# A graph-network kernel: the max and min scan over gathered edge rows as one VectorE operation on rows and their negatives

## The edit

The row scan keeps one row of 256 values a lane. A gather puts its 128 values straight into the first half of a place in the ring, ScalarE writes their negatives into the second half for four rows at once, and one VectorE operation adds the restart term to the row before and takes the maximum with the place itself, in place. The minimum is then the negative of the second half's maximum. The ring has 6 batches of 4 rows; a gather waits for the store of the batch six before and for one scanned row of the batch after that. The lanes have 344 rows in place of 350, and the plan of rows over slots changes: the last 13 slots carry 33 rows in place of 64, the first eight 24 in place of 16. ScalarE's operation for a batch stands at the top of the slot before the one that scans its first row. In the second stage the merge of the minimum changes its operation; some semaphores are joined, and the general path, which these inputs do not take, is fitted to it.

```diff
-REST = 350
+REST = 344
-WINDOWS = REST // WIN
+BATCH = 4
+NBATCH = REST // BATCH
+LANES_RING = 6
...
-_cost = [1.2 * (_s in SPLIT_SLOT or _s in SQUARE_SLOT) * 3 + 0.8 * (_s in AT_FRONT) + 1.05 * (_s - BACK in AT_FRONT)
+_cost = [1.2 * (_s in SPLIT_SLOT or _s in SQUARE_SLOT) + 0.8 * (_s in AT_FRONT) + 1.05 * (_s - BACK in AT_FRONT)
...
-    _s = min(range(ROWS_TO), key=lambda s: (_cost[s] + 0.52 * ROWS_BEHIND[s] - 0.3 * (s >= 78), s))
+    _s = min(range(ROWS_TO), key=lambda s: (_cost[s] + 0.48 * ROWS_BEHIND[s] + 1.0 * (s >= 78), s))
...
+ROW_SLOT = {_i: _s for _s in range(NSLOT) for _i in SCANNED[_s]}
+TURNED_IN = [[] for _ in range(NSLOT)]
+for _k in range(NBATCH):
+    TURNED_IN[max(ROW_SLOT[_k * BATCH] - 1, 0)].append(_k)
...
 SyncE, main_scan
-                        sp.wait_ge(main.scan_ops, 2 * WIN * (n + 1))
-                        sp.dma_start(hist_rest[:, k * WIN * 2 * F:(k + 1) * WIN * 2 * F],
-                                     histf[:, w * WIN * 2 * F:(w + 1) * WIN * 2 * F])\
-                            .then_inc(main.stored[w], 16)
+                        sp.wait_ge(main.scan_ops, BATCH * (n + 1))
+                        sp.dma_start(hist_rest[:, k * BATCH * 2 * F:(k + 1) * BATCH * 2 * F],
+                                     lanes[:, r].rearrange("p s f -> p (s f)")).then_inc(main.stored[r], 16)
...
 ScalarE
+            def negate(l, k):
+                n = l * NBATCH + k
+                r = n % LANES_RING
+                act.wait_ge(main.landed[r], 16 * BATCH * ring_uses(r, n + 1))
+                nc.scalar.activation(lanes[:, r, :, F:2 * F], lanes[:, r, :, 0:F], ACT.Copy, scale=-1.0)\
+                    .then_inc(negated, 1)
...
                 for s in range(NSLOT):
+                    for batch in TURNED_IN[s]:
+                        negate(l, batch)
...
 GpSimd, gather_rest
-                        if n > 1:
-                            pool.wait_ge(main.scan_ops, 2 * ((n - 2) * WIN + s + 1))
+                    if n >= LANES_RING:
+                        pool.wait_ge(main.stored[r], 16 * ring_uses(r, n))
+                    if n >= LANES_RING - 1:
+                        pool.wait_ge(main.scan_ops, BATCH * (n - LANES_RING + 1) + 1)
...
                         nc.gpsimd.indirect_dma_start(
-                            out=rows[:, w, s, :], out_offset=None, in_=tables[1 + l],
+                            out=lanes[:, r, s, 0:F], out_offset=None, in_=tables[1 + l],
...
 VectorE, scan_row
                 if s == 0:
-                    dve.wait_ge(main.landed[w], 16 * WIN * (n // 2 + 1))
-                    if n > 1:
-                        dve.wait_ge(main.stored[w], 16 * (n // 2))
+                    dve.wait_ge(negated, n + 1)
...
                 if done > 0:
                     dve.wait_ge(main.scan_ops, done)
-                v.scalar_tensor_tensor(hist[:, w, s, 0:F], last[:, 0:F], col, rows[:, w, s, :],
-                                       ALU.add, ALU.max).then_inc(main.scan_ops, 1)
-                if done > 0:
-                    dve.wait_ge(main.scan_ops, done + 1)
-                v.scalar_tensor_tensor(hist[:, w, s, F:2 * F], last[:, F:2 * F], col, rows[:, w, s, :],
-                                       ALU.subtract, ALU.min).then_inc(main.scan_ops, 1)
+                v.scalar_tensor_tensor(this, last, rest_neg[:, i:i + 1], this, ALU.add, ALU.max)\
+                    .then_inc(main.scan_ops, 1)
...
 VectorE, post
-                    v.tensor_tensor(lhs_ext[:, SLOT[t], P:2 * P], turn[:, b % 2, P:2 * P], extreme_low[l][:, b, :],
-                                    ALU.min).then_inc(merged, 1)
+                    v.scalar_tensor_tensor(lhs_ext[:, SLOT[t], P:2 * P], turn[:, b % 2, P:2 * P], -1.0,
+                                           extreme_low[l][:, b, :], ALU.mult, ALU.min).then_inc(merged, 1)
```

More of the change, by code:

```diff
@@ L64 @@
 ZERO_ROW, NEUTRAL_ROW = P * REST, P * REST + 1
-assert WINDOWS % 2 == 0 and MAX_DEGREE <= FIRST / 4
+assert REST % BATCH == 0 and MAX_DEGREE <= FIRST / 4
 SUM_RUN, EXTREME_RUN = [0, 1, 3, 5], [2, 4]
@@ L143, with ring_uses @@
 SCANNED = [range(_at[_s], _at[_s + 1]) for _s in range(NSLOT)]
+ROW_SLOT = {_i: _s for _s in range(NSLOT) for _i in SCANNED[_s]}
+TURNED_IN = [[] for _ in range(NSLOT)]
+for _k in range(NBATCH):
+    TURNED_IN[max(ROW_SLOT[_k * BATCH] - 1, 0)].append(_k)
+    assert _k < LANES_RING or ROW_SLOT[(_k - LANES_RING + 1) * BATCH] <= max(ROW_SLOT[_k * BATCH] - 1, 0)
+def ring_uses(r, n):
+    return (n - r + LANES_RING - 1) // LANES_RING
 SUM, EXTREME = 0, 1
@@ L212, in gnn_kernel @@
         picked = S[:, 0:2 * NT * P].rearrange("p (s q) -> p s q", s=2)
-        scanned = sb("scanned", [P, 2 * WIN * 3 * F])
+        scanned = sb("scanned", [P, max(2 * WIN * 3 * F, LANES_RING * BATCH * 2 * F)])
+        lanes = scanned[:, 0:LANES_RING * BATCH * 2 * F].rearrange("p (r s f) -> p r s f", r=LANES_RING, s=BATCH)
         rowsf = scanned[:]
         rows = rowsf[:, 0:2 * WIN * F].rearrange("p (w s f) -> p w s f", w=2, s=WIN)
-        histf = rowsf[:, 2 * WIN * F:]
+        histf = rowsf[:, 2 * WIN * F:2 * WIN * 3 * F]
         hist = histf.rearrange("p (w s f) -> p w s f", w=2, s=WIN)
@@ L238, in gnn_kernel @@
         runm = sb("runm", [P, 3, P])
-        lanem = sb("lanem", [P, 2, P])
+        lanem = sb("lanem", [P, P])
+        run_ends = sb("run_ends", [P, P])
         cin = sb("cin", [P, 2, P + 1])
@@ L346, in gnn_kernel @@
         run_count, carried, lane_whole = (tiny[:, i:i + 1] for i in (42, 43, 44))
-        ends_up_to = lanem[:, 0, :]
+        ends_up_to = run_ends[:]
         lane_start = slices[:, 0:3]
@@ L386, in gnn_kernel @@
         chunks_in = [sem("chunks_in0"), sem("chunks_in1")]
-        aligned_in = [sem(f"aligned_in{j}") for j in range(COLS)]
+        aligned_in = [sem("aligned_in0"), sem("aligned_in_rest")]
         aligned_turned = sem("aligned_turned")
@@ L444, in __init__ @@
             def __init__(self, name, partial=True, looped=True):
-                self.landed = [sem(name + "landed0"), sem(name + "landed1")]
+                ring = 2 if looped else LANES_RING
+                self.landed = [sem(name + f"landed{r}") for r in range(ring)]
                 self.scan_ops = sem(name + "scan_ops")
-                self.stored = [sem(name + "stored0"), sem(name + "stored1")]
+                self.stored = [sem(name + f"stored{r}") for r in range(ring)]
                 self.tail_turned = sem(name + "tail_turned")
@@ L472, in gnn_kernel @@
         general = ScanSems("g_")
-        extremes_landed = [sem("extremes_landed0"), sem("extremes_landed1")]
+        negated = sem("negated")
         general_chain = sem("general_chain")
@@ L549, in _ @@
             sp.wait_ge(zero_row, 64)
-            sp.dma_start(lift[NB + 1:NB + 2, :], fill_rows[1:2, 0:F]).then_inc(lift_in, 16)
+            sp.dma_start(lift[NB + 1:NB + 2, :], fill_rows[1:2, 0:F]).then_inc(fill_in, 16)
             for w in range(2):
@@ L1000, in finish_scan @@
             def finish_scan(z, g, stored, table, runs, first_end, node_ends):
-                for w in range(2):
-                    pool.wait_ge(z.stored[w], stored)
+                for w in range(len(z.stored)):
+                    pool.wait_ge(z.stored[w], stored[w])
                 nc.gpsimd.indirect_dma_start(
@@ L1018, in finish_scan, with gather_all @@
                         .then_inc(z.ext_in[b // (NT // len(z.ext_in))], 16)
-            def gather_all(r, landed, table):
+            def gather_all(r, table):
                 z = general
@@ L1033, in gather_all @@
                                 in_offset=bass.IndirectOffsetOnAxis(ap=stage[:, w, s:s + 1], axis=0))\
-                                .then_inc(landed[w], 16)
-                finish_scan(z, r, 16 * (1 + NIT * (r + 1)), history, P * STEPS, fixI[:, 0:1], endI)
+                                .then_inc(z.landed[w], 16)
+                finish_scan(z, r, [16 * (1 + NIT * (r + 1))] * 2, history, P * STEPS, fixI[:, 0:1], endI)
             def gather_rest(l):
                 pool.wait_ge(main.start, l + 1)
-                for k in range(WINDOWS):
-                    n, w = l * WINDOWS + k, k % 2
-                    for s in range(WIN):
-                        if n > 1:
-                            pool.wait_ge(main.scan_ops, 2 * ((n - 2) * WIN + s + 1))
-                        nc.gpsimd.indirect_dma_start(
-                            out=rows[:, w, s, :], out_offset=None, in_=tables[1 + l],
-                            in_offset=bass.IndirectOffsetOnAxis(ap=rest_idx[:, k * WIN + s:k * WIN + s + 1], axis=0))\
-                            .then_inc(main.landed[w], 16)
-                finish_scan(main, l, 16 * (WINDOWS // 2) * (l + 1), rest_history, P * REST, fixI[:, 1:2], restI)
+                for k in range(NBATCH):
+                    n = l * NBATCH + k
+                    r = n % LANES_RING
+                    if n >= LANES_RING:
+                        pool.wait_ge(main.stored[r], 16 * ring_uses(r, n))
```

(69 more changed lines are left out.)

22 lines of the change are left out of this document (7 added, 15 removed).

## What the kernel has to compute

```python
h = xi[dst] + xj[src] + b_pre          # xi, xj = x @ W_pre[:F], x @ W_pre[F:]
mean, mean_sq = segment_sum(h, dst, N) / degc, segment_sum(h * h, dst, N) / degc
std = sqrt(relu(mean_sq - mean * mean) + EPS_VAR)
mx, mn = segment_max(h, dst, N), segment_min(h, dst, N)
agg = concatenate([mean, mx, mn, std])
out = concatenate([x, agg, agg * amp, agg * att]) @ W_post + b_post
out = out @ W_lin + b_lin              # then a layer norm and a residual
```

## Where the time went without the edit

| what | value |
|---|---|
| median time, three runs | 1872.82 us |
| the three runs | 1872.35, 1872.82, 1880.16 us |
| span of the profiled execution | 1871.3 us |
| TensorE matmuls busy | 1394.3 us (75%) |
| VectorE busy | 1499.0 us (80%) |
| ScalarE busy | 443.6 us (24%) |
| GpSimd busy | 830.5 us (44%) |
| share of TensorE in the chain that ended last | 44% |
| share of VectorE in that chain | 25% |
| share of DMA in that chain | 12% |

### Its profile

The page is one execution under the profiler, slowest core; times in us unless marked ns, Lnnn a source line. Parts: engine busy times, 40 slices in busy tenths (PEclk is TensorE's granted clock), DMA queues, the critical chain, the costliest instruction groups (busy, mean ns, idle before and its releaser), DMA issues.

```text
span 1871.3 us, 31118 instructions
## 1 busy us (share of the span) xinstructions
PE 1394.3 (75%) x11444; PEld 1038.9 (56%) x11444; DVE 1499.0 (80%) x3642; ACT 443.6 (24%) x1002; POOL 830.5 (44%) x843
## 2 busy tenths in 40 slices
PE   0247777766996679999999952746999999995164
PEld 0146666666986446676666631333666666664032
DVE  7899999978615698999999854959989999996377
ACT  4346666651001301111111110130111111111011
POOL 3600000000600447667667774133766766777340
PEclk9968888888999789999999975968999999998586
DMA  5313333332650446677777652152776777765321
GB/s 125 115 71 134 131 138 140 140 140 69 203 175 18 138 145 218 226 257 254 235 227 259 219 167 96 31 185 89 253 235 237 238 234 236 253 222 186 123 72 28
DMA packets 116258, 311.74 MB, mean 167 GB/s; under 512 B 20784, under 2 KB 72452, under 8 KB 115758
## 3 DMA queue, kind: packets, MB, share of 16 engines
q1 hardware_dynamic: 64848, 146.57, 22.4%
q10 hardware_dynamic: 23470, 105.20, 15.8%
q0 software_dynamic: 27824, 58.54, 11.0%
HBM read 167.97 MB, written 142.32 MB: 166 GB/s over the span
## 4 chain that ended last, share of the span: by engine, by line
PE 44%; DVE 25%; DMA 12%; issue 6%; ACT 6%; POOL 4%; ACTq 2%; DVEq 0%; SPq 0%; POOLq 0%
PE ps L1105 21%; PE ps L1221 7%; DMA scanned<-table,rest_idx 4%; DMA counts<-A 4%; PE ps L1202 4%; DVE scanned L2124 4%; ACT A L747 3%; DVE accs L2089 3%; DVE accs L2071 3%; DVE scanned L2120 3%; PE ps L1233 3%; POOL scanned L1045 2%; PE ps L1316 2%; PE ps L1130 2%; DMA A<-counts 1%
## 5 line engine op out<-in xcount | busy, mean ns | idle before, releaser
L1045 POOL DMA_INDIRECT scanned<-table,rest_idx x700 | 700.6, 1001 | 486.7 <-DMA table<-Y 178.5
L1105 PE MATMUL ps<-big,A 125*128 125x128 bf16 (+1 forms) x7500 | 713.7, 252 | 37.4 <-ACT A L747 18.4
L1105 PEld LDWEIGHTS ps<-big,A 125*128 125x128 bf16 x7500 | 598.9, 101 | 146.9 <-ACT A L747 29.5
L2120 DVE SCALAR_TENSOR_TENSOR scanned<-scanned,rest_neg 128x128 f32<-128x128 f32 x700 | 242.2, 346 | 69.2 <-DMA scanned<-table,rest_idx 62.7
L1221 PE MATMUL ps<-S,big 126*128 126x500 bf16 (+1 forms) x1050 | 244.1, 371 | 60.6 <-DMA S<-picks 26.9
L2124 DVE SCALAR_TENSOR_TENSOR scanned<-scanned,rest_neg 128x128 f32<-128x128 f32 x700 | 242.1, 346 | 0.0
L2089 DVE TENSOR_TENSOR accs<-accs,ps 128x1000 f32<-128x1000 f32 (+1 forms) x154 | 166.2, 1079 | 42.7 <-PE ps L1233 42.5
L1221 PEld LDWEIGHTS ps<-S,big 126*128 126x128 bf16 x1050 | 95.1, 101 | 163.2 <-DVE accs L2089 43.4
L2071 DVE TENSOR_TENSOR accs<-accs,ps 128x1000 f32<-128x1000 f32 (+1 forms) x154 | 166.0, 1078 | 3.4 <-DVE big L1753 3.4
L1130 PE MATMUL ps<-scanned 128*128 128x150 bf16 x1050 | 113.1, 249 | 66.7 <-DVE scanned L1637 66.7
L1233 PE MATMUL ps<-S,lift 128*128 128x500 bf16 (+1 forms) x350 | 99.7, 365 | 84.6 <-DVE accs L2071 63.1
(11 more groups left out here) (378 smaller groups left out, 1437.3 us busy)
## 6 DMA issues: line engine op xcount, KB each, us to landing
rest_history<-scanned SPq DMA_DIRECT2D x100, 896.0 KB
A<-counts ACTq DMA_DIRECT2D x75, 800.0 KB
S<-picks SPq DMA_DIRECT2D x60, 640.0 KB, 7.2
picks<-S ACTq DMA_DIRECT2D x25, 800.0 KB, 3.3
counts<-A ACTq DMA_DIRECT2D x25, 800.0 KB, 3.3
scanned<-table,rest_idx POOLq DMA_INDIRECT x700
table<-Y SPq DMA_DIRECT2D x10, 320.0 KB, 2.5
S<-picks SPq DMA_DIRECT2D x10, 160.0 KB, 4.7
```

Of the source, the lines that this page charges most:

```text
L1045: nc.gpsimd.indirect_dma_start(out=rows[:, w, s, :], out_offset=None, in_=tables[1 + l], in_offset=bass.IndirectOffsetOnAxis(ap=rest_idx[: ...
L1105: m = nc.tensor.matmul(acc[:, bank, 0:width], A[0:NB, slot, a, :], XS[0:NB, a, c, 0:width], start=a == 0 and c == 0, stop=a == NT - 1 and ...
L2120: v.scalar_tensor_tensor(hist[:, w, s, 0:F], last[:, 0:F], col, rows[:, w, s, :], ALU.add, ALU.max).then_inc(main.scan_ops, 1)
```

## Measured

Faster: a run takes 4.0% less time than it did.

The kernel after takes 1801.17 us, median of four runs (1797.8 to 1802.68); the kernel before took 1875.36 us on the same chip (1872.35 to 1880.16). The ratio is 0.9596, 95% interval 0.9576 to 0.9617: about 76 us less by the ratio, 74 us by the medians.

The account below looks back on a forecast made before the run. TensorE was taken to bound the middle of each scan, and its wait for VectorE and gathered rows the end. The sum, 2 times 33 less 3, about 63 us less, gave 1810 us, range 1780 to 1855.

Parts of the forecast that it names:

- a gain at the end of each scan: End of each scan, where TensorE waits 26.4 us for VectorE and VectorE 26.0 us for gathered rows: the gain falls there.
- Most of it lies off the path: Middle of the scan: most of the freed VectorE time gains nothing, as TensorE is busy 99.33 of 100 us.
- the 10 us allowed: Middle of the scan: the expected gain there is under 10 us a layer.
- Thirty-one rows fewer at the end are worth 31 to 39 us a layer: Last 13 slots: 31 rows moved to the middle or dropped, each worth 1.0 to 1.25 us.
- GpSimd can just follow: Gathers in the scan: 344 at 1.25 us need 430 us of about 500, so GpSimd keeps up.
- About 70 us of VectorE a layer are freed: Row scan: at least 0.19 us saved on each of 344 rows and 0.69 us on each of six dropped.
- ScalarE's 50 us a layer lie off the path: Scan: ScalarE gains 86 operations of about 0.59 us, 50 us a layer, while busy 15.50 of 100 us.
- The second stage pays about 3 us: Second stage, after the scans: the change costs about 3 us in all.
- The way to the other side: Scan: late batches hold up ScalarE, store waits throttle gathers, adding 50 us a layer, about 1905 us; slower by over 0.5%: 0.09.

## Review

### Why the prediction was right in time and place, and wrong in how the gain comes about

The forecast was 1810 us, by a gain at the end of each scan; 1801.17 us were measured, and the gain is there: from slot 78, where the last 13 of the 91 slots begin, to the last slot it takes 42.5 us in place of 74.4 in layer 0 and 42.8 in place of 73.3 in layer 1. The main cause is that the gathers, one row for 128 lanes each, are hardly held back any more, together with a plan that takes rows out of the end: in the kernel before, a third window of gathered rows alone gained 27 us, the new plan alone 27 us, and both together 52 of the 76 us. Of the gathers of layer 0, 36 stood longer than 0.4 us before, 45.6 us beyond the usual gap of 0.3 us; now 3 do, with 5.8 us. From the first gather of layer 0 to the last, one comes every 456.9 / 343 = 1.33 us in place of 500.6 / 349 = 1.43 us. Point by point:

- **"Most of it lies off the path": right.** TensorE was busy 99.33 of 100 us in the middle of the scan and is now busy 99.51. The part of layer 0 before slot 78 got 2.7 us shorter, under the 10 us allowed.
- **"Thirty-one rows fewer at the end are worth 31 to 39 us a layer": right for the end, wrong for the whole.** With the new plan alone in the old kernel the end of layer 0 shrank by 32 us, but the middle grew by 21 us, and the kernel gained 27 us in all, not 63. The rows taken from the end have to be gathered earlier, and the old ring of 14 places did not let them be: from 725 to 1040 us VectorE waited 10.9 us for them in place of 1.1. With the new plan and a third window of gathered rows, 21 places, it waited for none there.
- **"GpSimd can just follow", 430 us of a scan of about 500: it did, but on an assumption that the old ring would not have met.** The sum took a gather as unblocked and did not ask what unblocks it. The deeper ring does, and it stood in the forecast only as a danger. The price was low as well: the forecast's own row gives 0.989 + 0.3 = 1.29 us a gather, not 1.25. Measured in layer 0, a gather takes 1.01 us on average and its gap 0.305 us, 452 us for 344 rows, of 457 us from the first gather to the last: GpSimd has next to nothing to spare.
- **"About 70 us of VectorE a layer are freed": wrong.** It added up recorded durations, 346 + 346 ns, but the two operations of a row overlap: three rows took 1.58 us before and 1.51 us after. By the distance of the starts a row takes 0.53 us before and 0.48 us after, which frees about 20 us a layer, the six rows included. With the one operation split in two again the kernel was 8 us slower; with the old plan of rows in both versions, the split cost 4 us, within the intervals. The operation that names the change is about a tenth of its gain. The Trainium skill, page "VectorE: DVE Perf Modes", section "Rules for kernel authors", advises for chained operations not to fuse for speed and to minimize their number; here halving the number paid next to nothing, because the wide one must wait for its forerunner's result: it follows after 0.51 us, where independent work follows after 0.40.
- **Fewer rows.** Six rows fewer a layer were counted with the rest of the plan. With eight more a layer the kernel took 15 us more, 0.92 us a row, so twelve rows are some 11 us by an estimate from that run. The remainder, 76 - 52 - 8 - 11 = 5 us, lies within the uncertainty of the parts, which were measured partly in the one kernel and partly in the other.
- **ScalarE's 50 us a layer lie off the path: right.** The negations take 86 times 0.63 us, 54 us a layer. With every batch negated twice the ratio was 0.9594 in place of 0.9596.
- **"The second stage pays about 3 us": not seen.** No row stood behind this term. From the last store of the scan to the end it took 116.0 us before (1755.32 to 1871.3) and 113.6 us after (1686.30 to 1799.9), and 108 to 115 us in the other versions.
- **The way to the other side was real, two batches off.** The forecast named ScalarE held up by late batches and gathers throttled to 1.55 us by the wait for a stored batch, a figure that it assumed, and 1905 us. With 4 batches in place of 6 the kernel took 1917.44 us, with 5 batches 1823.93 us. In the version with 4 a gather came every 510.1 / 343 = 1.49 us; from 725 to 1040 us the gathers stood up to 6.3 us before a store, ScalarE waited 207.8 us for landed rows, and TensorE, whose operands ScalarE makes, was busy 281.95 us in place of 310.79.

So the total came out near by luck, because two errors met: the plan was credited with more than it brings alone, and the ring with nothing. The Trainium skill, page "Perfetto Trace Analysis", section "Optimization Strategy", says that the same gap repeating on an engine that should be saturated can mean too little buffer space for the next tile. The kernel before shows gaps of that cause on GpSimd, though of unequal length: from 725 to 1040 us 99 of its gathers were released by the scan, 49.3 us in all, the usual gaps among them, and a third window alone gained 27 us. The forecast used such waits only to price a gather, 1.40 us in place of 1.25.

### What to carry to other kernels

When rows are moved to where an engine has time, ask whether what feeds them can come earlier, too: a plan and the depth of the ring behind it are worth each other, 27 us and 27 us here. Joining the buffer that data lands in with the buffer that results leave from holds each place until the store is done, and needs more places for the same lead: the whole change gained 4% with 24 places in batches of 4, lost 2% with 16, and lost 2.5% with 24 in batches of 8. Price a pair of operations by the distance of their starts in the timeline, not by the sum of their durations.

### What the runs showed of the hardware

- A VectorE operation that depends on the one before it comes later than one that does not. Behind the same 256-value operation, recorded with 0.48 us, independent work starts after 1060.18 - 1059.78 = 0.40 us (so in 249 of 276 places), and the next row of the scan, which the program lets wait for the row before it, after 0.51 to 0.52 us, or 0.58 to 0.59 us at the start of a batch, where it waits for ScalarE's negation, too. VectorE in the kernel after (start us, us):

```profile
1059.78 0.48 DVE L2140 SCALAR_TENSOR_TENSOR scanned<-scanned,rest_neg 128x256 f32<-128x256 f32 x1
1060.18 0.41 DVE L2090 COPY accs<-ps 128x250 f32<-128x250 f32 x1
```

- The Trainium skill, page "VectorE: DVE Perf Modes", section "The DRAIN you can't avoid", says that the next operation does not start until the pipe is empty, and that one that is not held starts earlier. Here the operations of 0.34 us start every 0.26 us, so by the recorded ends they overlap by 0.08 us; whether the pipe was empty by then no run here shows.
- GpSimd's indirect gathers of 128 rows of 512 bytes take 0.94 us in the median, 1.00 to 1.02 us on average, and a gap of 0.30 us when nothing holds them, in all versions. GpSimd in the kernel after:

```profile
855.65 0.94 POOL L1070 DMA_INDIRECT scanned<-table,rest_idx  x1 [0.30 <-issue]
856.90 0.95 POOL L1070 DMA_INDIRECT scanned<-table,rest_idx  x1 [0.30 <-issue]
```

  These follow each other after 1.25 us; on average it is 1.31 us, or 452 us for 344 rows, in a scan of layer 0 that now takes 465 us. So fewer rows or larger gathers are where more may be gained; the second was not tried.
